# Two graph layers over one 8192 x 8192 matrix: rows and columns dealt in another order, 256 KB transfers, half groups turned at once, and an earlier release of the last layer norm

**Trace summary.** The page is one execution under the profiler, slowest core; times in us unless marked ns, Lnnn a source line. Parts: engine busy times, 40 slices in busy tenths (PEclk is TensorE's granted clock), DMA queues, the critical chain, the costliest instruction groups (busy, mean ns, idle before and its releaser), DMA issues.

```text
span 1644.6 us, 18143 instructions
## 1 busy us (share of the span) xinstructions
PE 1603.7 (98%) x5550; PEld 1027.2 (62%) x5550; DVE 1376.1 (84%) x1221; ACT 413.6 (25%) x521; POOL 639.8 (39%) x950
## 2 busy tenths in 40 slices
PE   6999999999999999999999999999899999999996
PEld 2444565666666777777777877887454555555553
DVE  5668898888888968887998988889697898889885
ACT  0000222332233322333333334343111112212221
POOL 2004744044051422505050505048217545755575
PEclk9999999999999999999999999999999999999998
DMA  9999999999899578978786777678999999999990
GB/s 302 328 329 346 311 292 287 263 274 265 227 251 259 146 216 217 245 205 238 192 238 188 214 200 208 186 198 236 316 345 339 295 320 350 308 348 339 309 291 20
DMA packets 475792, 429.42 MB, mean 261 GB/s; under 512 B 54256, under 2 KB 472944, under 8 KB 475696
## 3 DMA queue, kind: packets, MB, share of 16 engines
q1 hardware_dynamic: 235296, 208.38, 45.5%
q10 hardware_dynamic: 235728, 208.57, 44.7%
q0 software_dynamic: 4672, 11.31, 2.0%
HBM read 420.18 MB, written 7.86 MB: 260 GB/s over the span
## 4 chain that ended last, share of the span: by engine, by line
PE 90%; ACTq 3%; DVE 3%; DMA 3%; POOL 1%; issue 0%; ACT 0%; POOLq 0%
PE sums L463 88%; ACTq L431 3%; PE fin L519 2%; DMA a_full<-adj 1%; DVE a_lo L604 1%; DMA in_z_lo<-adj 1%; DVE a_full L599 1%; DVE in_x_hi L599 1%; DMA x_full<-x 0%; DVE in_z_hi L599 0%; ACT a_hi L536 0%; POOL sq L390 0%; DVE x_hi L604 0%; POOL y_out L799 0%; POOL v L409 0%
## 5 line engine op out<-in xcount | busy, mean ns | idle before, releaser
L599 DVE STREAM_TRANSPOSE a_full<-a_full 128x1024 f32<-128x1024 f32 (+1 forms) x520 | 616.6, 1210 | 45.4 <-DMA a_full<-adj 44.8
L463 PE MATMUL sums<-a_full,x_full 128*128 128x512 f32 x948 | 425.3, 596 | 16.2 <-DMA x_full<-x 13.6
L604 DVE TENSOR_TENSOR a_lo<-a_full,a_hi 128x1024 fp32r<-128x1024 f32 x184 | 240.6, 1311 | 89.0 <-ACT a_hi L536 88.9
L463 PEld LDWEIGHTS sums<-a_full,x_full 128*128 128x128 f32 x948 | 179.6, 191 | 214.9 <-issue 185.3
L536 ACT ACTIVATE a_hi<-a_full 128x1024 fp32r<-128x1024 f32 x184 | 188.2, 1054 | 428.8 <-DVE a_full L599 192.8
L758 POOL DMA_DIRECT2D partial<-part x14 | 9.2, 658 | 516.8 <-ACT part L550 516.8
L463 PE MATMUL sums<-a_lo,x_hi 128*128 128x512 f32 x500 | 200.3, 401 | 0.9 <-DVE a_lo L604 0.8
L463 PE MATMUL sums<-a_lo,z_hi 128*128 128x512 f32 x470 | 188.0, 400 | 1.5 <-DVE a_lo L604 1.5
L463 PE MATMUL sums<-a_hi,z_lo 128*128 128x512 f32 x434 | 189.3, 436 | 0.0
L463 PE MATMUL sums<-a_hi,z_hi 128*128 128x512 f32 x434 | 170.3, 393 | 0.0
L463 PE MATMUL sums<-a_hi,x_lo 128*128 128x512 f32 x360 | 156.2, 434 | 4.2 <-ACT a_hi L536 4.2
(11 more groups left out here) (113 smaller groups left out, 2051.1 us busy)
## 6 DMA issues: line engine op xcount, KB each, us to landing
a_full<-adj SPq DMA_DIRECT2D x1016, 128.0 KB, 5.8
a_full<-adj ACTq DMA_DIRECT2D x1016, 128.0 KB, 6.6
in_z_hi<-adj SPq DMA_DIRECT2D x192, 128.0 KB, 7.1
in_z_hi<-adj ACTq DMA_DIRECT2D x192, 128.0 KB, 7.9
in_z_lo<-adj SPq DMA_DIRECT2D x192, 128.0 KB, 7.2
in_z_lo<-adj ACTq DMA_DIRECT2D x192, 128.0 KB, 8.2
in_x_hi<-adj SPq DMA_DIRECT2D x144, 128.0 KB, 8.4
in_x_hi<-adj ACTq DMA_DIRECT2D x144, 128.0 KB, 9.0
```

The costliest lines, as they stand in the source:

```text
L463: return nc.tensor.matmul(dst, left, right, start=start, stop=False, skip_group_check=True)
L599: nc.vector.transpose(chunk, chunk).then_inc(turned, 1)
L604: nc.vector.tensor_tensor(pair_of(room(unit.group, low=True), unit), pair_of(room(unit.group), unit), high_of(pair).bitcast(F32), ALU.subtract
```

**Timings so far.**

| what | value |
|---|---|
| median of 3 runs (lowest, highest) | 1646.3 us (1646.01, 1648.03) |
| the profiled execution's own time, and its span | 1646.42 us, 1644.6 us |
| TensorE matmul busy | 1603.7 us, 98% of the span |
| VectorE busy | 1376.1 us, 84% (of it 616.6 us in 520 turns of `a_full`, mean 1210 ns) |
| ScalarE busy, GpSimd busy | 413.6 us, 639.8 us |
| bytes moved, mean rate | 429.42 MB, 261 GB/s |
| TensorE, first 200 us: wait for `x_full` loads / for turns | 13.8 us / 2.6 + 1.6 us |
| TensorE, 1100 to 1610 us: wait for the high half / for the rest | 4.2 us / 2.3 us |

**Reference program.**

```python
def L0(X, A, w, W_agg):
    agg = relu((A @ X) @ W_agg)
    s = sigmoid(w)[:, None]
    return s * agg + (1.0 - s) * X

def L1(features, adj, weight):
    adj_norm = adj / sum(adj, axis=1, keepdims=True)
    return relu(adj_norm @ (features @ weight)) + 1e-4

x = layernorm(x + L0(x, adj, w, W_agg))        # x: (8192, 128), adj: (8192, 8192), float32
x = layernorm(x + L1(x, adj, weight))
```

**Patch.** Rows of a block and columns of a group are dealt over strips, quadrants and units in another order. In it a quadrant's strips of a group follow each other evenly in memory, so that one transfer brings 8 strips of 256 columns (256 KB) instead of 4 (128 KB); the very first group keeps pieces of 4 strips. Each piece of a row that is read is still 256 columns long. A group is turned in two instructions of twice the size. A group with a single block of columns (seven of them, in the second layer) now loads the columns of both blocks (256 instead of 128) and turns only its own. In the first group, the first block of `x` is loaded ahead of the matrix and the second behind it. The copies out of the accumulator put the rows back in order (`agg_strips`). The loads of `w` become 32 instead of 16. For the last row block, the column of `x_full` that its layer norm needs is put back by GpSimd before the layer norm of the block before, not after it, and VectorE's last layer norm keeps its intermediate in a free half of `part` instead of in `v`, which GpSimd uses.

```diff
+        size = 1 if n == 0 else 2
+        self.pieces = [(a, a + size) for a in range(0, 4, size)]
...
-        landed.append(64 * len(held[k]))
+        for a, b in g.pieces:
+            in_buffer[k, a] = in_buffer.get((k, a), 0) + 64
+            landed[g.n, a] = in_buffer[k, a]
+        turns_to.append((turns_to[-1] if turns_to else 0) + len(g.pieces))
...
-        for t in range(UT):
-            at = max(at, g.first - (FAR_AHEAD if far else TURN_AHEAD) + t * len(g.cols))
-            chunk_at.setdefault(at, []).append((g, t))
-
-    a_chunks = adj.rearrange("(S w b t i) (C q k) -> S b t C q i w k",
-                             w=4, b=4, t=UT, i=Q, q=4, k=B)
-    x_rows = x.rearrange("(S q b t i) d -> S b q i t d", q=4, b=4, t=UT, i=Q)
-    out_rows = out.rearrange("(S q b t i) d -> S b q i t d", q=4, b=4, t=UT, i=Q)
-    w_rows = w.rearrange("(S q b t i) -> S q (b t) i", q=4, b=4, t=UT, i=Q)
+        for a, b in g.pieces:
+            at = max(at, g.first - (FAR_AHEAD if far else TURN_AHEAD) + a * len(g.cols))
+            turn_at.setdefault(at, []).append((g, a, b))
+
+    a_tiles = adj.rearrange("(S s b i) (C q k) -> S b C q i s k",
+                            s=STRIPS, b=PAIR, i=Q, q=4, k=PAIR * P)
+    x_rows = x.rearrange("(S q t b i) d -> S b q i t d", q=4, b=PAIR, t=UT, i=Q)
+    out_rows = out.rearrange("(S q t b i) d -> S b q i t d", q=4, b=PAIR, t=UT, i=Q)
+    w_rows = w.rearrange("(S q t b i) -> S q (t b) i", q=4, b=PAIR, t=UT, i=Q)
...
+        def squares(a):
+
+            return a.rearrange("p (s t b k) -> p b t s k", s=STRIPS, t=UT, b=PAIR)
+
         def unit_of(a, unit):
 
-            g = unit.group
-            rows = a[:, 0:STRIPS * g.units * Q].rearrange("p (s k) -> p s k", s=STRIPS)
-            return rows[:, :, unit.at * Q:(unit.at + 1) * Q]
+            return squares(a)[:, unit.c % 2, unit.t]
 
         def pair_of(a, unit):
-            g = unit.group
-            size = STRIPS * g.units * Q
-            rows = a[:, 0:size].rearrange("p (s k) -> p s k", s=STRIPS)
-            return rows[:, :, unit.at * Q:(unit.at + 2) * Q].rearrange("p s (t k) -> p t s k", t=2)
+            return squares(a)[:, unit.c % 2, unit.t:unit.t + 2]
...
+        def by_strips(a):
+            return a.rearrange("p (q t i) -> p q t i", q=4, t=UT)
+
+        def agg_strips(j):
+
+            return agg[:, j % 2, :].rearrange("p (t q i) -> p q t i", q=4, t=UT)
...
-            buffer = room(g)
-            wide_k = len(g.cols) * P
-            at = (g.cols[0] % 4) * P
-            for t in range(UT):
+            tile = a_tiles[g.r // 2, g.r % 2, g.cols[0] // 2]
+            strips = room(g).rearrange("p (s k) -> p s k", s=STRIPS)
+            for a, b in g.pieces:
                 for q in (2 * half, 2 * half + 1):
-                    dst = buffer[q * Q:(q + 1) * Q, t * 4 * wide_k:(t + 1) * 4 * wide_k]
-                    src = a_chunks[g.r // 4, g.r % 4, t, g.cols[0] // 4, q]
-                    queue.dma_start(dst.rearrange("p (w k) -> p w k", w=4),
-                                    src[:, :, at:at + wide_k]).then_inc(chunk_loaded[k][t], 16)
-
-        def load_x(queue, g, half):
-            for c in g.cols:
-                for q in (2 * half, 2 * half + 1):
-                    queue.dma_start(x_full[q * Q:(q + 1) * Q, c], x_rows[c // 4, c % 4, q]
-                                    ).then_inc(x_loaded[c], 16)
+                    queue.dma_start(strips[q * Q:(q + 1) * Q, 4 * a:4 * b], tile[q, :, 4 * a:4 * b]
+                                    ).then_inc(piece_loaded[k][a], 16)
+
+        def load_x(queue, c, half):
+            for q in (2 * half, 2 * half + 1):
+                queue.dma_start(x_full[q * Q:(q + 1) * Q, c], x_rows[c // 2, c % 2, q]
+                                ).then_inc(x_loaded[c], 16)
+
+        def load_group(queue, g, half):
+
+            cols = g.cols if g.job == 0 else ()
+            if g.n == 0:
+                load_x(queue, cols[0], half)
+            load_half(queue, g, half)
+            for c in cols[g.n == 0:]:
+                load_x(queue, c, half)
...
                     if t % 2 == 0:
-                        pe.wait_ge(turned, UT * (g.n + 1))
+                        pe.wait_ge(turned, turns_to[g.n])
...
-                nc.scalar.activation(agg[:, j % 2, :], acc(j), ACT.Copy).then_inc(agg_ready, 1)
+                nc.scalar.activation(agg_strips(j), by_strips(acc(j)), ACT.Copy
+                                     ).then_inc(agg_ready, 1)
...
-            def turn(g, t):
-                size = Q * g.units * 4
-                dve.wait_ge(chunk_loaded[place[g.n]][t], landed[g.n])
-                chunk = room(g)[:, t * size:(t + 1) * size]
-                nc.vector.transpose(chunk, chunk).then_inc(turned, 1)
+            def turn(g, a, b):
+                dve.wait_ge(piece_loaded[place[g.n]][a], landed[g.n, a])
+                size = STRIPS // 4 * PAIR * P
+                piece = room(g)[:, a * size:b * size]
+                if len(g.cols) == 1:
+                    piece = piece.rearrange("p (x b k) -> p b x k", b=PAIR, k=Q)[:, g.cols[0] % 2]
+                nc.vector.transpose(piece, piece).then_inc(turned, 1)
...
+            v_last = part[:, len(with_part) % 2].rearrange("p (t d) -> p t d", t=UT)
             dve.wait_ge(last_whole, 1)
             dve.wait_ge(act_done, NJ)
-            step(nc.vector.scalar_tensor_tensor(v[:, :, :], act_out[:, :, :], OUT_EPS,
+            step(nc.vector.scalar_tensor_tensor(v_last, act_out[:, :, :], OUT_EPS,
                                                 x_full[:, jobs[-1][1]], ALU.add, ALU.add))
...
-            for S in range(NB // 4):
+            for S in range(NB // 2):
                 for q in range(4):
-                    at, half = q * Q + S % 2 * (Q // 2), S // 2 * Q
-                    pool.dma_start(w_turn[at:at + Q // 2, half:half + Q], w_rows[S, q]
+                    at, half = q * Q + S % 4 * (Q // 4), S // 4 * Q
+                    pool.dma_start(w_turn[at:at + Q // 4, half:half + Q], w_rows[S, q]
                                    ).then_inc(w_loaded, 16)
...
+                if j == NJ - 2:
+
+                    c = jobs[-1][1]
+                    pool.wait_ge(mul_done, max(unit.u for unit in units if unit.c == c) + 1)
+                    g.tensor_copy(x_full[:, c, :, D - 1], x1_last[:, c]).then_inc(last_whole, 1)
...
-            r = jobs[-1][1]
-            pool.wait_ge(mul_done, max(unit.u for unit in units if unit.c == r) + 1)
-            g.tensor_copy(x_full[:, r, :, D - 1], x1_last[:, r]).then_inc(last_whole, 1)
```

More of the change, by code:

```diff
@@ L204, in build @@
     in_order = [3, 4, 5, 0, 1, 2, 6]
-    place, before, landed, held = [], [], [], {}
+    place, before, held = [], [], {}
+    landed, in_buffer, turns_to = {}, {}, []
     for g in groups:
@@ L239, in build @@
         loads_at.setdefault(at, []).append(g)
-    chunk_at = {}
+    turn_at = {}
     at = -FAR_AHEAD
@@ L283, in build @@
         w_turn = sb("w_turn", [P, NB * UT])
[L284 to L287, removed]
+        w_in = sb("w_in", [P, NB // 2, UT, PAIR])
+        exp_w = sb("exp_w", [P, NB // 2, UT, PAIR])
+        gate = sb("gate", [P, NB // 2, UT, PAIR])
+        keep = sb("keep", [P, NB // 2, UT, PAIR])
         minus_half = sb("minus_half", [P, UT])
@@ L305, in build @@
         fin = ps("fin", [P, 2, 2, B])
-        chunk_loaded = [[sem(f"chunk_loaded{k}_{t}") for t in range(UT)] for k in range(NALL)]
+        piece_loaded = [[sem(f"piece_loaded{k}_{a}") for a in range(4)] for k in range(NALL)]
         turned = sem("turned")
@@ L445, in store_last @@
             for q in (2 * half, 2 * half + 1):
-                queue.dma_start(out_rows[r // 4, r % 4, q], last_out[q * Q:(q + 1) * Q]
+                queue.dma_start(out_rows[r // 2, r % 2, q], last_out[q * Q:(q + 1) * Q]
                                 ).then_inc(last_stored, 16)
@@ L453, in _ @@
             for g in groups:
-                load_half(sp, g, 0)
-                if g.job == 0:
-                    load_x(sp, g, 0)
+                load_group(sp, g, 0)
             store_last(sp, 0)
@@ L532, in high @@
                 pair = split_at[unit.u]
-                act.wait_ge(turned, UT * (unit.group.n + 1))
+                act.wait_ge(turned, turns_to[unit.group.n])
                 if hi_free[pair]:
@@ L562, in relu @@
                 for t in range(UT):
-                    scale = inv_sum[:, j % 2, t // 2, t % 2:t % 2 + 1] if second else gate[:, r, t:t + 1]
+                    scale = inv_sum[:, j % 2, t // 2, t % 2:t % 2 + 1] if second else gate[:, r // 2, t, r % 2:r % 2 + 1]
                     last = nc.scalar.activation(act_out[:, t, :], out_dense(j, t)[:, 0:D],
@@ L568, in _ @@
             for g in groups[:len(upper)]:
-                load_half(act, g, 1)
-                if g.job == 0:
-                    load_x(act, g, 1)
+                load_group(act, g, 1)
             act.dma_start(w0[:, :], w_agg).then_inc(weights_loaded, 16)
```

(38 more changed lines are left out.)

**Estimate beforehand.** The prediction took TensorE to bound the kernel, its matmuls busy 1603.7 of 1644.6 us. Its terms summed as 1646.3 - 2.7 + 1.0 - 1.5 + 0.5 = 1643.6 us, with a range of 1639.5 to 1648.5.

**Outcome.** The edit hardly moved the run time (+0.44%).

| what | before | after |
|---|---|---|
| median (lowest, highest) | 1646.3 us (1646.01, 1648.03) | 1655.31 us (1654.01, 1655.62) |
| ratio after / before, 95% interval | | 1.0044 [1.0032, 1.0056] |
| the profiled execution's own time, and its span | 1646.42 us, 1644.6 us | 1654.01 us, 1652.2 us |
| TensorE matmul busy | 1603.7 us | 1605.7 us |
| VectorE busy | 1376.1 us | 1361.4 us |

The kernel became slower: by 9.0 us when the medians are compared, by 0.44% or 7.2 us by the ratio, and the profiled span grew by 7.6 us. Engine totals don't show why, so the two traces are laid over each other: both hold the same 5550 matmul records in the same order, and the start of the nth (counted from 0) in one less that of the nth in the other is the lag of the changed kernel at that point of the work.

A forecast was written before the change was run, and what follows sets the result against it.

The forecast's parts named there:

- Where the second layer takes over, half as many DMA issues return 1.5 us: Second layer taking over buffers: TensorE waits 4.2 us for high halves behind ScalarE's DMA issues; halving issues may return 1.5 us.
- The earlier start of the last layer norm saves 2.7 us, all on the path to the end: Tail: GpSimd puts the column back before its four stores, so VectorE's last layer norm starts earlier, -2.7 us.
- The start and the larger turns cost 1.0 us: Start: 256 KB of `x` ahead of the matrix and later, larger turns delay the early groups, together +1.0 us.
- Only the 41 us in which TensorE doesn't run can move: Whole kernel: matmul number and shapes stay, so only the roughly 41 us of start, waits and tail can move.
- The seven single groups' 7 MB are absorbed but for 0.5 us: Second layer: 7 MB more, some 22 us of transfer, nearly all absorbed by the queue's 145.6 us buffer waits; +0.5 us.
- The warning that larger pieces could make the second layer wait for data: Second layer: if a third of the 7 MB's 22 us reached TensorE, about 1651 us; chance of slower 0.12.

**Why the prediction was wrong.**

The main cause of the slowdown is an order on VectorE. By turning a group in two pieces instead of four, the change moved the due place of the first layer's very last turn two units forward, and the two turns of the second layer's first group, which are queued right behind it, moved with it, ahead of a subtraction that TensorE needed next. The two turns took 4.5 us and waited 0.80 us for data between them (until 1146.2 us), and for that time the subtraction stood behind them. TensorE stood for 4.8 us and then ran its next 12 products at 1.2 instead of 2.4 GHz (2.4 us more); soon after it stood for another 4.6 us, where the kernel before waits 4.2. With those two turns alone put back to their old place, and the larger transfers and turns kept, the kernel took 1647.3 us instead of 1655.3, level with the kernel before (ratio 1.0002 [0.9993, 1.0012]). With each half turned in two steps at the same early places the stall stayed (1653.8 us), and so it did with transfers of 128 KB (1660.0 us), so neither size causes it.

The high half for that subtraction was ready at 1142.3 us, and the subtraction waits for nothing else in the code, yet it started only at 1148.46. The Trainium skill ("Perfetto Trace Analysis", "Tensor Engine Instruction (MATMUL, LD_WEIGHTS)") says that VectorE, ScalarE and GpSimd take their instructions strictly in order. This trace agrees: VectorE stood idle for 0.80 us before the second turn with that subtraction ready behind it.

Point by point (the lag is how much later than in the kernel before TensorE starts the same of its 5550 products, the matmuls):

- *Where the second layer takes over, half as many DMA issues return 1.5 us.* This step failed. It counted the issues on ScalarE but didn't follow where each turn comes in VectorE's order. TensorE's lag grew there by 4.7 us (1.70 us at matmul 4120, 6.39 at 4400), and its wait for high halves was 4.6 us, not less than the 4.2 before. With the turns at their old place that wait was 1.3 us and the lag fell by 2.5 us over the same stretch (1.10 to -1.38). An issue takes about as long for 256 KB as for 128 KB (median 0.47 and 0.45 us on ScalarE), so a gain from fewer issues is plausible; but with nothing changed there, another run's lag moved by 1.2 us over that stretch, and no run isolates the issues.
- *The earlier start of the last layer norm saves 2.7 us, all on the path to the end.* The start did come 2.6 us earlier relative to the relu, but the path was wrong. The last thing in the program is a drain on GpSimd (8.56 us), the instruction with which that engine closes the program; it begins when GpSimd's own stores have landed and doesn't wait for VectorE. With this part alone in the kernel before, the time stayed (ratio 0.9998 [0.9988, 1.0007]). The chain of waits in the profile's page led through GpSimd's column to VectorE and the last store, since its views leave a drain out; SyncE's last store had been seen by SyncE at 1642.9 us, though, 1.7 us ahead of the span's end, and the prediction didn't ask what filled that gap.
- *Left out: the 16 more transfers of `w` on GpSimd.* The prediction put them at nothing and gave no reason. They return at the end, as 1.31 us more of that drain (9.87 us): 81.7 ns for each transfer. With `w` in 8 transfers the drain took 7.91 us and the kernel 1651.7 us instead of 1655.3 (ratio to the kernel before 1.0029 instead of 1.0044). The Trainium skill ("VectorE: DVE Perf Modes", "The DRAIN you can't avoid") gives about 12 ns on all five engines for the drains of the preamble and the postamble. Whether the last drains here are of that kind isn't shown: SyncE's took 7 ns, but ScalarE's 0.15 us, VectorE's 0.73, TensorE's 1.19 and GpSimd's 8.56 to 9.87, and for this kernel's end the measurement decides.
- *The start and the larger turns cost 1.0 us.* Near enough: the lag was 1.3 us at matmul 400. It was 0.5 us when the halves were turned in two steps, but 0.9 us in a run whose start was that of the kernel before, so how much of it the turns cost can't be told from chance.
- *Only the 41 us in which TensorE doesn't run can move.* Not quite: TensorE's busy time rose by 2.0 us with the same products. The 12 that ran at the lower clock behind the longer wait took 5.2 us instead of 2.8.
- *The seven single groups' 7 MB are absorbed but for 0.5 us.* Held: between matmuls 4400 and 5549 the lag grew by 0.7 us. SyncE's queue still waited for free buffers for 220.6 of the 460 us from 1150 to 1610.

The measured terms are 0 (layer norm), 1.3 (start), 4.7 (takeover), 0.7 (second layer) and 1.3 us (drain), where -2.7 + 1.0 - 1.5 + 0.5 = -2.7 had been put down. They can't simply be added, because the end doesn't hang on the last product (7.08 us later) but on GpSimd, which took up the relu of the block before the last 6.25 us later; with 1.31 us of drain that is the 7.6 us by which the profiled span grew (the medians: 9.0, the ratio: 7.2). The warning that larger pieces could make the second layer wait for data pointed to the right group, whose turns waited 0.80 us for data. But the larger part was the turns themselves in the wrong place, it fell on the first layer's last units, not on the second layer, and the 7 MB named as its cause cost next to nothing.

What stays open: why transfers of 128 KB in the new layout, with turns of a half, took 4.6 us more than those of 256 KB. They hold ScalarE for longer (3.70 instead of 1.82 us for the same megabyte), but the kernel before pays that too, so it isn't the whole reason.

**What to carry to other kernels.**

When work on an in-order engine is cut into coarser pieces, write down its order before and after, and look for what now stands ahead of an instruction that the bound engine waits for; a piece holds up everything behind it by its own length and by any wait for its data. Before counting on a shorter tail, find which engine arrives last at the very end, with waits and drains included, and not only the end of the last useful work. Setting one place in the order back is a cheap test, and here it brought the time from 1655.3 to 1647.3 us and left the rest of the change even with what was before.

**What the runs showed of the hardware.**

- GpSimd's drain at the end of the program grows with the number of transfers that it has issued over the whole program, 81.7 ns each: 7.911 us after 96, 8.564 after 104 (in two kernels, to the nanosecond), 9.868 to 9.871 after 120 (in four). That 16 more transfers in the first 20 us lengthen the end of a 1650 us program was not expected.
- Issuing matrix transfers from ScalarE took its time by the transfer, not by the byte, where the queue didn't hold it up: four of 256 KB took 1.82 us, eight of 128 KB 3.70 us.
- A turn of 128 x 2048 took 2.30 us and one of 128 x 1024 1.22 us, so halving their number saved little: VectorE's busy time fell by some 15 us of 1376.
